# Setup table load, chain steps and two attention steps placed on other queues and engines in a fused attention and stream-mixing kernel

## The chip, the cores and the metric

The kernel runs on one core of a Trainium2 chip. The metric is the device time of one execution in microseconds (us). TensorE (PE in the profile) multiplies, VectorE (DVE) and GpSimd (POOL) do elementwise work, ScalarE (ACT) evaluates functions, and SyncE (SP) only issues transfers. The ACT, SP and POOL programs issue DMAs, and each engine runs its own instructions in order.

## The reference, cut to what matters

The input x is 128 sequences of 64 tokens by 1024 channels, all in float32. Two rank-16 adapters are chosen by an id for each sequence. The middle of the function is this (shortened):

```
h = adapter1(x)                                   # rank 16
q, k, v = h * sign-like vectors, 4 heads of 256
attn = where(causal, sigmoid(4 * q k^T / 16), 0)
x = x + attn @ v
u = adapter2(x)                                   # rank 16
logits = rmsnorm(u) @ [W_res, W_pre, W_post].T + base      # 24 per token
H_res = sinkhorn(logits[:16], 50 iterations, tau=0.1)      # 4x4 per token
H_pre, H_post = softmax(...), softmax(...)
out = x + gated mixing of u's 4 streams by H_res + H_post * ((H_pre . u) @ W_branch)
```

## The kernel before

Two sequences make a pair (128 tokens fill the partitions), four pairs make a group, and there are 16 groups. Setup builds small tables in DRAM: `c_table` multiplies adapter 2's B (`b2_tab`) with adapter 1's A and stores `tab_c`; `l_table` needs adapter 2's A (`a2_tab`, 4 MB, in `cbuf`) and makes `tab_lg`. Both exist on PE (lines 431 to 472) and on ACT (695 to 726).

Then come 32 slots. Slots 0 to 15 handle one group each: in slot b the attention of group b (`magnitude`, `power`, `logarithm`, `minus`, `weight`, `mask`, `attend`, `diag_o`, `keep_o`, `cross`, `u2`), the first products of group b+1 (`xb`, `split`, `turn`, `query`, `score`), and in slots 4 to 13 one or two products for the branch table (`branch`, counts in `BRANCH`). Slots 16 to 31 make the output of one group each (`turn_u`, `final`, `add`).

`mask` multiplies the attention weights by the causal mask. The first half of a group (two pairs, 128x512) goes to POOL (line 1302), the second to DVE (1022). `attend` on PE waits for both. `diag_o` (DVE, 1031) then spreads the attention output from PSUM into a block-diagonal `obd`, with the two masks of `C_MR`; `keep_o` (ACT, 776) copies the same PSUM and waits for `diag_o`; `cross` on PE waits for both.

The Sinkhorn iteration runs beside all of this in four chains of 16 pairs each, written by hand into the order of every engine as ticks m = 0 to 105. Each slot has 12 points (8 from slot 16 on), and `rounds` gives the ticks due at a point: 10.1 ticks a slot, chain c beginning in the middle of slot 4c+4. So chains 0 to 3 begin in slots 4, 8, 12 and 16; two or three overlap from slot 8 to 22. An ordinary tick is a weighing (`k_weigh`, DVE 1089, or POOL 1315 for one chain in slots 12 to 19), a sum (`k_add`, DVE 1096), a logarithm and an exponential (ACT 790, 794). The chain's multipliers lie in PSUM where there is room, otherwise in SBUF. Special ticks are the start (m = 1 to 10), the restart in the middle (52 and 53) and the end (103 to 105). Within a point all engines take the chains in the same order, and the steps of a chain wait for each other by the counters `k_v` and `k_a`.

POOL's order in a slot b from 1 to 15 is: ticks of point 0, `spread_m(b+1)`, points 1 to 3, `spread_c`, point 4, `spread_l`, points 5 and 6, `mask`, point 7, fetch of `m_g`, point 8, fetch of `c_g`, point 9, fetch of `lg_g`, points 10 and 11. The ticks in it are only the weighings of one chain in slots 12 to 15.

Of the kernel before, what the change touches and what calls it, by code (L numbers as in the profile page):

```python
# [33 lines left out]
P = 128  # L34
# [12 lines left out]
CP = 16  # L47
# [5 lines left out]
A_PTS, C_PTS = 12, 8  # L53
PACKED = 8


# [56 lines left out]
def program(nc, io):  # L113
    with ExitStack() as ctx:
# [168 lines left out]
        def _(sp):  # L283
# [33 lines left out]
            for k, w in enumerate(("h_res", "h_pre", "h_post")):  # L317
# [357 lines left out]
        def _(act):  # L675
# [6 lines left out]
            for half in range(2):  # L682
# [4 lines left out]
                          io["w_branch"].rearrange("(k p) c -> p k c", p=P)).then_inc(in_w, 16)  # L687
            act.wait_ge(b_in[1], 256)
            for n in range(2, 4):
                act.wait_ge(x_in[n], 16)  # L690
            for k in range(4):
                act.dma_start(a2_tab[:, 2048 * k:2048 * k + 2048],
                              io["a2c"][:, 2048 * k:2048 * k + 2048]).then_inc(in_a2, 16)

# [221 lines left out]
        def _(dve):  # L916
# [181 lines left out]
            def tick_first(slot, c, m):  # L1098

                p0 = c * CP  # L1100
                if m == 1:
                    dve.wait_ge(k_a[c], 2)
                    dve.tensor_tensor(z24[c], lg_all[:, p0:p0 + CP, :],
                                      bc(rstd[c], 2, [P, CP, 24]), ALU.mult).then_inc(k_v[c], 1)
                    dve.wait_ge(in_h, 64)
                    dve.wait_ge(k_v[c], 1)
                    dve.tensor_tensor(z24[c], z24[c], bc(base24[:, :], 1, [P, CP, 24]), ALU.add
                                      ).then_inc(k_v[c], 1)
# [4 lines left out]
                elif m == 2:  # L1113
# [3 lines left out]
                    dve.wait_ge(k_v[c], 4)  # L1117
                    dve.tensor_tensor(z4(c), z4(c), bc(s4(c), 3, [P, CP, 4, 4]), ALU.subtract
                                      ).then_inc(k_v[c], 1)
                elif m == 3:  # L1120
# [5 lines left out]
                    dve.tensor_reduce(s4(c), t4(c), AX, ALU.add).then_inc(k_sum[c], 1)  # L1126
                    dve.wait_ge(k_v[c], 6)
                    dve.tensor_tensor(z4(c), z4(c), bc(d4(c), 2, [P, CP, 4, 4]), ALU.subtract
                                      ).then_inc(k_v[c], 1)
                elif 4 <= m < 52:  # L1130
# [4 lines left out]
                elif m == 52:  # L1135
                    if not on_pool(slot, c, m):
                        k_weigh(c, HALF - 1, False)
                elif m == 53:
                    dve.wait_ge(k_v[c], 13)
                    dve.wait_ge(k_ln[c], HALF)  # L1140
                    dve.tensor_tensor(z4(c), z4(c),
                                      bc(lcol[c].rearrange("p (t j) -> p t j", j=4), 2,
                                         [P, CP, 4, 4]), ALU.subtract).then_inc(k_v[c], 1)
                elif m == 54:
# [3 lines left out]
                elif 55 <= m < 103:  # L1148
                    if not on_pool(slot, c, m):
                        k_weigh(c, m - 4, (m - 55) % 2 == 1)  # L1150
                elif m == 103:
                    dve.wait_ge(k_uv[c], 2 * HALF - 1)
                    dve.tensor_tensor(t4(c), kr[c].rearrange("p (t i j) -> p t i j", i=4, j=4),
                                      bc(uv_at(c, 2 * HALF - 2).rearrange("p (t i) -> p t i", i=4), 3,
                                         [P, CP, 4, 4]), ALU.mult).then_inc(k_v[c], 1)
                elif m == 104:
                    dve.wait_ge(k_v[c], 16)
                    dve.reciprocal(s4(c), d4(c)).then_inc(k_v[c], 1)
                elif m == 105:
                    dd = d_all[:, p0:p0 + CP, :].rearrange("p t (n w j) -> p t n w j", n=4, w=2)  # L1160
                    dve.wait_ge(k_v[c], 12)
                    dve.tensor_tensor(dd[:, :, :, 1, :],
                                      bc(hp[c][:, :, 4:8], 3, [P, CP, 4, 4]),
                                      bc(hp[c][:, :, 0:4], 2, [P, CP, 4, 4]), ALU.mult
                                      ).then_inc(d_ok[c], 1)

            def tick_last(c, m):
                if 4 <= m < 52:
                    k_add(c, m - 3)
                    if m == 4:  # L1170

                        dve.tensor_reduce(s2(c), zh(c), AX, ALU.max).then_inc(k_v[c], 1)
                        dve.wait_ge(k_v[c], 8)
                        dve.tensor_tensor(h4(c), zh(c), bc(s2(c), 3, [P, CP, 2, 4]), ALU.subtract
                                          ).then_inc(k_v[c], 1)
                    elif m == 6:
                        dve.wait_ge(k_a[c], 5)
                        dve.tensor_reduce(s2(c), h4(c), AX, ALU.add).then_inc(k_v[c], 1)
                    elif m == 7:
                        dve.wait_ge(k_v[c], 10)  # L1180
                        dve.reciprocal(s2(c), s2(c)).then_inc(k_v[c], 1)
                    elif m == 8:
                        dve.wait_ge(k_v[c], 11)
                        dve.tensor_tensor(h4(c), h4(c), bc(s2(c), 3, [P, CP, 2, 4]), ALU.mult
                                          ).then_inc(k_v[c], 1)
                elif m == 52:
                    k_add(c, HALF - 1)

                    dve.tensor_tensor(z4(c), z4(c),
                                      bc(lrow[c].rearrange("p (t i) -> p t i", i=4), 3,  # L1190
                                         [P, CP, 4, 4]), ALU.subtract).then_inc(k_v[c], 1)
                elif 55 <= m < 103:
# [27 lines left out]
            for b in range(NGRP):  # L1220
# [12 lines left out]
                ticks(b, 8, A_PTS)  # L1233
                mask(b)
                ticks(b, 9, A_PTS)
                diag_o(b)
                ticks(b, 10, A_PTS)
# [24 lines left out]
        def _(pool):  # L1262
# [38 lines left out]

            def mask(g):

                u, body = g % 2, g // 2
                pool.wait_ge(s_exp[u], 2 * body + 1)
                v = prob[:, u, 0:2, :].rearrange("p j (h t) -> p (j h) t", h=H)
                pool.tensor_tensor(v, v, bc(con[:, C_CAU:C_CAU + T], 1, [P, 2 * H, T]), ALU.mult  # L1307
                                   ).then_inc(p_ok[u], 1)

            def k_weigh(c, n, row):  # L1310

                if n == 1:
# [6 lines left out]
                                      [P, CP, 4, 4]), ALU.mult).then_inc(k_w[c], 1)  # L1319

            def ticks(slot, k, pts):
                for turn in rounds(slot, k, pts):
                    for c, m in turn:
                        if on_pool(slot, c, m):
# [17 lines left out]
            for b in range(NGRP):  # L1342
                u, body = b % 2, b // 2
                if b == 0:
# [4 lines left out]
                    spread_c(0)  # L1349
                    mask(0)  # L1350
                    pool.wait_ge(tg_out, 144)
# [3 lines left out]
                else:  # L1355
# [139 lines left out]
```

## Time and profile before

| what | value |
| --- | --- |
| median of 3 runs | 696.51 us (695.23 to 697.4) |
| profiled execution, its own time | 695.69 us |
| its span | 693.9 us |
| DVE busy | 460.6 us (66%), 1156 instructions |
| PE busy | 509.7 us (73%) |
| ACT busy | 326.4 us (47%) |
| POOL busy | 241.2 us (35%) |
| DMA | 166.15 MB, mean 239 GB/s |

In the rows below, a timeline row has the start in us, the time from first start to last end, engine, line, operation, out<-in, shapes, how many instructions it merges, and in brackets the engine's idle time before it and what ended it. A row of busy time by stretch has the stretch, its length, then busy us and count of PE, PEld (weight loads), DVE, ACT and POOL, the granted clock of PE as a share of 2.4 GHz, the DMA share and GB/s. A row of groups has the count, busy us, mean ns of one, and idle time before with what ended it.

Busy time counts each record in full; successive DVE or ACT records overlap by about 0.1 us, so the step from one start to the next is what an instruction costs when the engine is full. A slot is taken to end where DVE has made the second copy of `u2` (line 1047), and from slot 16 on with the eighth `add` (1248). By that measure slot 0 ends at 87.5 us, slot 3 at 125.7, slot 7 at 194.7, slot 15 at 383.0, slot 22 at 560.7 and slot 31 at 689.0.

### The profile page before, as it was taken

How to read it: one execution, taken by the hardware profiler on the slowest of the kernel's cores; microseconds unless marked ns; L12 is line 12 of the kernel's file. 1: busy time of each engine (PE TensorE's matmuls, PEld its weight loads, DVE VectorE, ACT ScalarE, POOL GpSimd, SP SyncE). 2: the span in 40 equal slices, each digit the busy share in tenths (PEclk: the TensorE clock that was granted, in tenths of full speed). 3: DMA queues.
4: the chain of work that ended last, by engine and by line, in shares of the span. 5: the costliest groups of instructions: out<-in, count | busy, mean ns of one | idle time of the engine just before them, and what ended most of it. 6: DMA issues, size and time to landing. Idle time of an engine off the chain costs nothing.

```text
span 693.9 us, 14501 instructions
## 1 busy us (share of the span) xinstructions
PE 509.7 (73%) x5004; PEld 352.4 (51%) x5004; DVE 460.6 (66%) x1156; ACT 326.4 (47%) x1120; POOL 241.2 (35%) x275
## 2 busy tenths in 40 slices
PE   3648879678897855774651677577768889999996
PEld 3537757566675644554431443344444555556563
DVE  5201124577768878888897288898888898983332
ACT  0014334366655667667767245555554544431110
POOL 0110265622431330233434622444533134434330
PEclk9959868967767778867755597788899799999998
DMA  7999189888766476440290126367678789999997
GB/s 233 353 362 334 21 276 311 253 279 276 244 216 179 136 242 204 124 131 26 58 339 1 62 92 242 113 222 276 241 269 281 269 281 371 353 400 403 399 407 298
DMA packets 91932, 166.15 MB, mean 239 GB/s; under 512 B 12278, under 2 KB 62211, under 8 KB 90771
## 3 DMA queue, kind: packets, MB, share of 16 engines
q1 hardware_dynamic: 86418, 144.57, 60.2%
q0 software_dynamic: 3872, 9.80, 4.4%
q10 hardware_dynamic: 1568, 10.85, 3.9%
q8 instruction: 40, 0.66, 0.4%
q14 instruction: 34, 0.27, 0.1%
HBM read 124.62 MB, written 44.76 MB: 244 GB/s over the span
## 4 chain that ended last, share of the span: by engine, by line
DVE 40%; PE 20%; ACT 12%; issue 9%; SPq 8%; POOL 5%; DMA 5%; ACTq 0%; DVEq 0%; POOLq 0%
DVE zone L1089 14%; DVE zone L1096 11%; DVE xt L1248 7%; ACT zone L790 5%; PE ps L640 4%; ACT ps L794 4%; SPq L310 3%; DMA cbuf<-tab_t 3%; POOL zone L1315 2%; PE ps L648 2%; PE ps L503 2%; PE ps L559 2%; PE ps L442 2%; SPq L366 2%; PE ps L549 2%
## 5 line engine op out<-in xcount | busy, mean ns | idle before, releaser
L790 ACT ACTIVATE zone<-zone 128x64 f32<-128x64 f32 x396 | 99.2, 251 | 171.5 <-DVE zone L1096 170.9
L640 PE MATMUL ps<-cbuf 128*64 128x256 f32 x1024 | 143.1, 424 | 41.6 <-ACT cbuf L904 20.9
L1096 DVE TENSOR_REDUCE zone<-zone 128x64 f32<-128x256 f32 x388 | 151.6, 414 | 24.4 <-POOL zone L1315 18.6
L1089 DVE TENSOR_TENSOR zone<-zone,ps 128x256 f32<-128x256 f32 x314 | 126.2, 416 | 45.9 <-ACT ps L794 45.1
L640 PEld LDWEIGHTS ps<-cbuf 128*64 128x64 f32 x1024 | 75.5, 150 | 95.3 <-issue 54.2
L1248 DVE TENSOR_TENSOR xt<-xt,ps 128x512 f32<-128x512 f32 x128 | 85.2, 679 | 43.6 <-PE ps L648 40.4
L1402 POOL TENSOR_TENSOR ubuf<-d_all,u_all 128x512 f32<-128x512 f32 x64 | 66.6, 1061 | 66.8 <-PE ps L618 57.0
L503 PE MATMUL ps<-xt,bt 128*32 128x128 f32 x2048 | 81.4, 325 | 6.2 <-DMA bt<-in_bx 3.9
L794 ACT ACTIVATE ps<-zone 128x64 f32<-128x64 f32 x318 | 72.4, 228 | 10.0
L503 PEld LDWEIGHTS ps<-xt,bt 128*32 128x32 f32 x2048 | 69.4, 151 | 13.8 <-DMA bt<-in_bx 4.2
L648 PE MATMUL ps<-av,obd 32*128 32x256 f32 x512 | 75.2, 412 | 0.0
L1315 POOL TENSOR_TENSOR zone<-zone 128x256 f32<-128x256 f32 x62 | 40.0, 644 | 90.4 <-ACT zone L794 89.6
L1307 POOL TENSOR_TENSOR prob<-prob,con 128x512 f32<-128x512 f32 x16 | 20.4, 1275 | 137.0 <-ACT prob L774 137.0
L904 ACT ACTIVATE cbuf<-ps 128x512 f32<-128x512 f32 x64 | 36.5, 585 | 55.7 <-PE ps L618 55.6
L648 PEld LDWEIGHTS ps<-av,obd 32*128 32x128 f32 x512 | 45.5, 192 | 30.9 <-issue 27.2
L575 PE MATMUL ps<-lbd,b2t 128*128 128x160 f32 x32 | 11.3, 444 | 54.6 <-ACT b2t L785 54.6
L618 PE MATMUL ps<-con,ubuf 128*128 128x128 f32 x256 | 39.6, 298 | 13.6 <-POOL ubuf L1402 13.6
L1019 DVE SCALAR_TENSOR_TENSOR prob<-ps,soft 128x512 f32<-128x512 f32 x32 | 21.4, 682 | 35.3 <-ACT soft L768 35.3
L618 PEld LDWEIGHTS ps<-con,ubuf 128*128 128x128 f32 x256 | 29.5, 149 | 26.8 <-POOL ubuf L1402 14.2
L483 PE MATMUL ps<-ubuf,cbuf 128*128 128x256 f32 x128 | 41.3, 479 | 0.0
L575 PEld LDWEIGHTS ps<-lbd,b2t 128*128 128x128 f32 x32 | 6.5, 251 | 59.3 <-ACT b2t L785 58.7
L1389 POOL TENSOR_TENSOR obd<-o_all,con 128x512 f32<-128x512 f32 x16 | 17.1, 1066 | 51.6 <-PE ps L648 50.1
(130 smaller groups left out, 637.5 us busy)
## 6 DMA issues: line engine op xcount, KB each, us to landing
xt<-in_x SPq DMA_DIRECT2D x32, 1024.0 KB, 7.0
xt<-in_xrow SPq DMA_DIRECT2D x32, 1024.0 KB, 7.3
out<-xt SPq DMA_DIRECT2D x32, 1024.0 KB, 6.1
bt<-in_bx SPq DMA_DIRECT2D x256, 64.0 KB
cbuf<-tab_t SPq DMA_DIRECT2D x128, 128.0 KB, 4.0
zone<-in_b2g ACTq DMA_DIRECT2D x2, 2048.0 KB, 12.0
cbuf<-in_a2c ACTq DMA_DIRECT2D x4, 1024.0 KB, 13.4
tab_t<-av SPq DMA_DIRECT2D x8, 512.0 KB
```

What stands on the lines that cost most here:

```text
L483: mm = pe.matmul(ps[:, 3, (j - j0) * HD:(j - j0 + 1) * HD], a2_tab[:, c * D + g * P:c * D + (g + 1) * P], wbr[:, k * HD:(k + 1) * HD], sta ...
L503: mm = pe.matmul(ps[32 * j:32 * j + 32, 0, w * P:(w + 1) * P], bt[:, u, w, 32 * j:32 * j + 32, c], xt[:, u, j, c * P:(c + 1) * P], start=( ...
L618: mm = pe.transpose(ps[:, j % 2, h * P:(h + 1) * P], ubuf[:, j % 2, h * P:(h + 1) * P], ident)
L640: pe.matmul(ps[64 * q:64 * q + 64, 4 + j, h * HD:(h + 1) * HD], ut[:, u, j, n * P + 64 * q:n * P + 64 * q + 64], t2[:, u, 2 * j + q, :], s ...
L648: mm = pe.matmul(ps[:, 4 + j, h * HD:(h + 1) * HD], obd[rows, u, n * P:(n + 1) * P], av[rows, u, n * HD:(n + 1) * HD], start=False, stop=T ...
L790: act.activation((lrow if row else lcol)[c], small[c], ACT.Ln).then_inc(k_ln[c], 1)
L794: act.activation(uv_at(c, n), (lrow if row else lcol)[c], ACT.Exp, scale=-1.0).then_inc(k_uv[c], 1)
L1089: dve.tensor_tensor(t4(c), (kr if row else kc)[c] .rearrange("p (t i j) -> p t i j", i=4, j=4), bc(uv_at(c, n - 1).rearrange("p (t j) -> p ...
L1096: dve.tensor_reduce(s4(c), t4(c), AX, ALU.add).then_inc(k_sum[c], 1)
L1248: dve.tensor_tensor(v, v, ps[:, 4 + j, :], ALU.add).then_inc(f_ok[j], 1)
L1315: pool.tensor_tensor(st[c].rearrange("p (t i j) -> p t i j", i=4, j=4), (kr if row else kc)[c] .rearrange("p (t i j) -> p t i j", i=4, j=4 ...
L1402: pool.tensor_tensor(ubuf[:, b, :].rearrange("p (k r j) -> p k r j", r=R, j=H), bc(d_all[:, pair, :].rearrange("p (k j) -> p k j", j=H), 2 ...
```

## The change

- The four loads of `a2_tab` go from ACT's queue, where they stood behind a wait for all of `load_a(1)`, to SP's queue, right behind the issue of `load_a(1)`. ACT has no wait between its weight loads and `c_table`.
- Of each chain, nine elementwise steps go from DVE to POOL (`k_special`): the two of m = 1, one each of m = 2, 3, 4, 8, the two subtractions of m = 52 and 53, and the product into `d_all`, which also goes from m = 105 to m = 10. The scaling of `z24` stays on DVE, in m = 2.
- From slot 8 on (`EASED`) POOL masks both halves, the second right after point 7 and ahead of its three fetches, and ACT makes `diag_o` as two activations (Copy with a scale for each partition) ahead of `keep_o`.

```diff
+            for k in range(4):                      # SP, behind load_a(1)
+                sp.dma_start(a2_tab[:, 2048 * k:2048 * k + 2048],
+                             io["a2c"][:, 2048 * k:2048 * k + 2048]).then_inc(in_a2, 16)
             sp.wait_ge(avt_made, 2)
             sp.dma_start(tab_av, a1t).then_inc(av_out, 16)
             load_a(2)
...
-            act.wait_ge(b_in[1], 256)
-            for n in range(2, 4):
-                act.wait_ge(x_in[n], 16)
-            for k in range(4):
-                act.dma_start(a2_tab[:, 2048 * k:2048 * k + 2048], ...)
...
+            def diag_o(g):                          # ACT
+                u, body = g % 2, g // 2
+                act.wait_ge(o_mm[u], 4 * body + 4)
+                for q in range(2):
+                    ins = act.activation(
+                        obd[:, u, :].rearrange("p (h q t) -> p h q t", h=H, q=2)[:, :, q, :],
+                        ps[:, 2, 0:256].rearrange("p (h t) -> p h t", h=H), ACT.Copy,
+                        scale=con[:, C_MR + q:C_MR + q + 1])
+                ins.then_inc(obd_ok[u], 1)
...
                 ticks(b, 9, A_PTS)                  # ACT
+                if b >= EASED:
+                    diag_o(b)
                 keep_o(b)
...
-                mask(b)                             # DVE, and diag_o(b) likewise
+                if b < EASED:
+                    mask(b)
...
+            def k_special(c, m):                    # POOL
+                if m == 1:
+                    pool.wait_ge(k_a[c], 2)
+                    pool.tensor_tensor(z24[c], lg_all[...], bc(rstd[c], ...), ALU.mult)
+                    pool.wait_ge(k_v[c], 1)
+                    pool.tensor_tensor(z24[c], z24[c], bc(base24, ...), ALU.add)
+                elif m == 2:                        # waits k_v 4; z - row maximum
+                elif m == 3:                        # waits k_a 3, k_v 6; z - column maximum
+                elif m == 4:                        # waits k_v 8; h - maximum
+                elif m == 8:                        # waits k_v 11; h * 1/sum
+                elif m == 10:                       # waits k_v 12; product into d_all
+                elif m == 52:                       # waits k_uv HALF-1; z - lrow
+                elif m == 53:                       # waits k_v 13, k_ln HALF; z - lcol
...
             def ticks(slot, k, pts):                # POOL
                 for turn in rounds(slot, k, pts):
                     for c, m in turn:
                         ...
+                        k_special(c, m)
...
-                    mask(b)                         # POOL
+                    mask(b, 0)
                 ticks(b, 7, A_PTS)
+                if b >= EASED:
+                    mask(b, 1)
```

## Rows read from the trace of the kernel before

**Rows 1.** Busy time by stretch: slot 10, slot 14, slots 23 to 31.
```profile
240.00:263.40 23.40, 16.42 (x196) 12.20 (x192) 18.41 (x54) 15.21 (x54) 6.45 (x7) 0.78 0.60 190
...
338.10:362.30 24.20, 11.62 (x128) 8.13 (x118) 22.51 (x66) 17.68 (x70) 9.07 (x14) 0.64 0.79 269
...
560.70:689.00 128.30, 120.13 (x968) 75.44 (x968) 80.90 (x160) 36.21 (x111) 47.20 (x46) 1.00 0.98 372
```

**Rows 2.** Timeline of ACT, setup.
```profile
42.37 2.25 ACTq L692 DMA_DIRECT2D cbuf<-in_a2c  x4
44.66 1.21 ACT L701 ACTIVATE cst<-ps 128x256 f32<-128x256 f32 x4 [42.63 <-issue]
```

**Rows 3.** Timeline of PE, setup.
```profile
28.37 3.72 PE L442 MATMUL ps<-zone,o_all 128*128 128x256 f32 x16
45.10 13.64 PE L442 MATMUL ps<-zone,o_all 128*128 128x256 f32 x48 [13.01 <-ACT cst L701]
...
67.25 3.62 PE L454 MATMUL ps<-cbuf,ubuf 128*24 128x256 f32 x61
70.80 7.69 PE L463 MATMUL ps<-cbuf 128*64 128x64 f32 x256
```

**Rows 4.** The loads of `a2_tab` (line 692): issue to landing.
```profile
DMA to landing us min/median/max: 10.0/13.4/17.3
```

**Rows 5.** DMA of 0 to 90 us in 40 slices of 2.25 us.
```profile
GB/s 5 88 240 288 366 358 284 289 383 417 453 419 260 146 349 412 354 296 288 324 384 437 419 415 414 344 355 376 417 267 53 16 7 7 0 21 40 15 155 409
```

**Rows 6.** Timeline of SP's queue, setup.
```profile
42.16 23.55 SPq L310 DMA_DIRECT2D bt<-in_bx  x16
79.71 0.38 SPq L328 DMA_DIRECT2D tab_lg<-av  x1
```

**Rows 7.** Busy time by stretch, setup.
```profile
34.20:51.20 17.00, 6.10 (x14) 4.88 (x15) 0.00 (x0) 2.36 (x7) 3.09 (x3) 0.50 1.03 361
51.20:81.90 30.70, 25.99 (x525) 23.12 (x523) 4.71 (x17) 11.55 (x32) 3.80 (x4) 1.00 0.58 207
```

**Rows 8.** Groups by line and shape.
```profile
L1315 POOL TENSOR_TENSOR zone<-zone 128x256 f32<-128x256 f32 x62 | 40.0, 644 | 90.4 <-ACT zone L794 89.6
...
L1307 POOL TENSOR_TENSOR prob<-prob,con 128x512 f32<-128x512 f32 x16 | 20.4, 1275 | 137.0 <-ACT prob L774 137.0
...
L780 ACT ACTIVATE o_all<-ps 128x256 f32<-128x256 f32 x16 | 6.1, 382 | 15.5 <-DVE obd L1035 15.2 <-issue 0.2
```

**Rows 9.** Timeline of slot 10, `branch` to the tick after `diag_o`.
```profile
254.40 3.73 PE L483 MATMUL ps<-ubuf,cbuf 128*128 128x256 f32 x8
...
259.28 0.69 DVE L1035 TENSOR_TENSOR obd<-ps,con 128x512 f32<-128x512 f32 x1 [2.37 <-PE ps L549]
...
259.89 0.74 DVE L1089 TENSOR_TENSOR zone<-zone,ps 128x256 f32<-128x256 f32 x2
...
260.99 0.26 ACT L790 ACTIVATE zone<-zone 128x64 f32<-128x64 f32 x1 [0.54 <-DVE zone L1096]
```

**Rows 10.** Timeline of POOL, slots 12 and 14.
```profile
299.25 0.97 POOL L1267 DMA_INDIRECT m_g<-tab_m,idx  x1
...
353.13 0.64 POOL L1315 TENSOR_TENSOR zone<-zone 128x256 f32<-128x256 f32 x1
```

**Rows 11.** Timeline of DVE, slots 4, 8, 9, 12 and 14.
```profile
132.90 2.44 DVE L1103 TENSOR_TENSOR zone<-lg_all,zone 128x384 f32<-128x384 f32 x1 [0.67 <-ACT zone L812]
...
208.74 2.40 DVE L1118 TENSOR_TENSOR zone<-zone 128x256 f32<-128x256 f32 x1
...
236.74 0.61 DVE L1141 TENSOR_TENSOR zone<-zone 128x256 f32<-128x256 f32 x1
...
300.09 0.56 DVE L1103 TENSOR_TENSOR zone<-lg_all,zone 128x384 f32<-128x384 f32 x1 [0.34 <-ACT zone L812]
...
354.29 1.06 DVE L1096 TENSOR_REDUCE zone<-zone 128x64 f32<-128x256 f32 x3
```

**Rows 12.** Timeline of ACT, slot 12: the matrix of chain 2.
```profile
308.57 0.66 ACT L799 ACTIVATE zone<-zone 128x256 f32<-128x256 f32 x1
```

More of the change, by code:

```diff
@@ L54 @@
 PACKED = 8
+EASED = 8
 BRANCH = [0] * 4 + [1] * 4 + [2] * 6 + [0] * 2
@@ L687, in _ @@
                           io["w_branch"].rearrange("(k p) c -> p k c", p=P)).then_inc(in_w, 16)
-            act.wait_ge(b_in[1], 256)
-            for n in range(2, 4):
-                act.wait_ge(x_in[n], 16)
-            for k in range(4):
-                act.dma_start(a2_tab[:, 2048 * k:2048 * k + 2048],
-                              io["a2c"][:, 2048 * k:2048 * k + 2048]).then_inc(in_a2, 16)
             def c_table():
@@ L1100, in tick_first @@
                 p0 = c * CP
[L1101 to L1108, printed above, removed]
+                if m == 2:
                     dve.wait_ge(k_v[c], 2)
@@ L1112, in tick_first @@
                                       ).then_inc(k_v[c], 1)
-                elif m == 2:
                     dve.wait_ge(k_v[c], 3)
                     dve.tensor_reduce(s4(c), z4(c), AX, ALU.max).then_inc(k_v[c], 1)
-                    dve.wait_ge(k_v[c], 4)
-                    dve.tensor_tensor(z4(c), z4(c), bc(s4(c), 3, [P, CP, 4, 4]), ALU.subtract
-                                      ).then_inc(k_v[c], 1)
                 elif m == 3:
@@ L1126, in tick_first @@
                     dve.tensor_reduce(s4(c), t4(c), AX, ALU.add).then_inc(k_sum[c], 1)
-                    dve.wait_ge(k_v[c], 6)
-                    dve.tensor_tensor(z4(c), z4(c), bc(d4(c), 2, [P, CP, 4, 4]), ALU.subtract
-                                      ).then_inc(k_v[c], 1)
                 elif 4 <= m < 52:
@@ L1137, in tick_first @@
                         k_weigh(c, HALF - 1, False)
[L1138 to L1143, printed above, removed]
                 elif m == 54:
@@ L1158, in tick_first @@
                     dve.reciprocal(s4(c), d4(c)).then_inc(k_v[c], 1)
[L1159 to L1165, printed above, removed]
             def tick_last(c, m):
@@ L1170, in tick_last @@
                     if m == 4:
+                        dve.wait_ge(k_v[c], 7)
                         dve.tensor_reduce(s2(c), zh(c), AX, ALU.max).then_inc(k_v[c], 1)
-                        dve.wait_ge(k_v[c], 8)
-                        dve.tensor_tensor(h4(c), zh(c), bc(s2(c), 3, [P, CP, 2, 4]), ALU.subtract
-                                          ).then_inc(k_v[c], 1)
                     elif m == 6:
@@ L1181, in tick_last @@
                         dve.reciprocal(s2(c), s2(c)).then_inc(k_v[c], 1)
[L1182 to L1185, printed above, removed]
                 elif m == 52:
                     k_add(c, HALF - 1)
-                    dve.tensor_tensor(z4(c), z4(c),
-                                      bc(lrow[c].rearrange("p (t i) -> p t i", i=4), 3,
-                                         [P, CP, 4, 4]), ALU.subtract).then_inc(k_v[c], 1)
                 elif 55 <= m < 103:
@@ L1233, in _ @@
                 ticks(b, 8, A_PTS)
-                mask(b)
+                if b < EASED:
+                    mask(b)
                 ticks(b, 9, A_PTS)
-                diag_o(b)
+                if b < EASED:
+                    diag_o(b)
                 ticks(b, 10, A_PTS)
@@ L1300, in spread_l, with mask @@
                                    bc(m4, 2, [P, 4, NLG]), ALU.mult).then_inc(bdl_ok[u], 1)
-            def mask(g):
+            def mask(g, k):
                 u, body = g % 2, g // 2
-                pool.wait_ge(s_exp[u], 2 * body + 1)
-                v = prob[:, u, 0:2, :].rearrange("p j (h t) -> p (j h) t", h=H)
+                pool.wait_ge(s_exp[u], 2 * body + k + 1)
+                v = prob[:, u, 2 * k:2 * k + 2, :].rearrange("p j (h t) -> p (j h) t", h=H)
                 pool.tensor_tensor(v, v, bc(con[:, C_CAU:C_CAU + T], 1, [P, 2 * H, T]), ALU.mult
@@ L1319, in k_weigh @@
                                       [P, CP, 4, 4]), ALU.mult).then_inc(k_w[c], 1)
+            def k_special(c, m):
+                p0 = c * CP
+                z = zz[c].rearrange("p (t i j) -> p t i j", i=4, j=4)
+                h = hp[c].rearrange("p t (w j) -> p t w j", w=2)
+                s = hsum[c].rearrange("p (t w) -> p t w", w=2)
+                if m == 1:
+                    pool.wait_ge(k_a[c], 2)
+                    pool.tensor_tensor(z24[c], lg_all[:, p0:p0 + CP, :],
+                                       bc(rstd[c], 2, [P, CP, 24]), ALU.mult).then_inc(k_v[c], 1)
+                    pool.wait_ge(in_h, 64)
+                    pool.wait_ge(k_v[c], 1)
+                    pool.tensor_tensor(z24[c], z24[c], bc(base24[:, :], 1, [P, CP, 24]), ALU.add
+                                       ).then_inc(k_v[c], 1)
+                elif m == 2:
+                    pool.wait_ge(k_v[c], 4)
+                    pool.tensor_tensor(z, z, bc(small[c].rearrange("p (t i) -> p t i", i=4), 3,
+                                                [P, CP, 4, 4]), ALU.subtract).then_inc(k_v[c], 1)
+                elif m == 3:
+                    pool.wait_ge(k_a[c], 3)
+                    pool.wait_ge(k_v[c], 6)
+                    pool.tensor_tensor(z, z, bc(dif[c].rearrange("p (t j) -> p t j", j=4), 2,
+                                                [P, CP, 4, 4]), ALU.subtract).then_inc(k_v[c], 1)
+                elif m == 4:
+                    pool.wait_ge(k_v[c], 8)
+                    pool.tensor_tensor(h, z24[c][:, :, 16:24].rearrange("p t (w j) -> p t w j", w=2),
+                                       bc(s, 3, [P, CP, 2, 4]), ALU.subtract).then_inc(k_v[c], 1)
+                elif m == 8:
+                    pool.wait_ge(k_v[c], 11)
+                    pool.tensor_tensor(h, h, bc(s, 3, [P, CP, 2, 4]), ALU.mult
+                                       ).then_inc(k_v[c], 1)
+                elif m == 10:
+                    dd = d_all[:, p0:p0 + CP, :].rearrange("p t (n w j) -> p t n w j", n=4, w=2)
+                    pool.wait_ge(k_v[c], 12)
+                    pool.tensor_tensor(dd[:, :, :, 1, :],
+                                       bc(hp[c][:, :, 4:8], 3, [P, CP, 4, 4]),
+                                       bc(hp[c][:, :, 0:4], 2, [P, CP, 4, 4]), ALU.mult
+                                       ).then_inc(d_ok[c], 1)
+                elif m == 52:
+                    pool.wait_ge(k_uv[c], HALF - 1)
+                    pool.tensor_tensor(z, z, bc(lrow[c].rearrange("p (t i) -> p t i", i=4), 3,
+                                                [P, CP, 4, 4]), ALU.subtract).then_inc(k_v[c], 1)
+                elif m == 53:
+                    pool.wait_ge(k_v[c], 13)
+                    pool.wait_ge(k_ln[c], HALF)
+                    pool.tensor_tensor(z, z, bc(lcol[c].rearrange("p (t j) -> p t j", j=4), 2,
+                                                [P, CP, 4, 4]), ALU.subtract).then_inc(k_v[c], 1)
@@ L1349, in _ @@
                     spread_c(0)
-                    mask(0)
+                    mask(0, 0)
                     pool.wait_ge(tg_out, 144)
```

## The prediction

> **What bounds the kernel now.** I read first the busy time by stretch, then the timelines where it left a question. There are three regimes. In setup no engine is full: ACT waits 42.63 us before its first eviction of `c_table` [rows 2], PE stops for 13.01 us on that eviction [rows 3], and the transfers run at 350 to 450 GB/s from 18 us on, apart from two dips near 30 us, and die away after 67 us [rows 5]. In slots 8 to 22 it is the chains: DVE is busy for 18.41 of 23.40 us in slot 10 and 22.51 of 24.20 in slot 14 [rows 1]. From slot 23 to the end PE (120.13 of 128.30 us) and the transfers (share 0.98) are full [rows 1], and DVE work that goes away there gives nothing. So the sum is made of setup and slots 4 to 22, and what they give carries through: everything later starts from counters, not from a clock.
>
> **Setup.** Before, ACT issues the `a2_tab` loads at 42.37, when `load_a(1)` has landed; the last, issued 42.37 + 2.25 less 0.5 = 44.1, lands 17.3 us later, at 61.4 [rows 2, 4]. ACT's first eviction comes at 44.66 [rows 2]; PE, idle until then, runs the first of the remaining products at a granted clock of 0.50, the lower level [rows 7], and does the sixteen in 13.64 us, to 58.74 [rows 3]. After the change the first four go at 28.37 in 3.72 us, 0.93 each; sixteen follow one another in 14.2 us, to 42.6. So `c_table` is 16 us earlier. That is not yet a gain, since `l_table` needs `a2_tab`. Ahead of its landing stand the rest of `load_a(1)`, to about 44 us, 4.2 MB of `a2_tab`, and `tab_c`'s 2.1 MB store, which now runs at 36 to 49 us. With about 5.5 MB left at 44 and 0.41 MB/us [rows 5] the tables land at 57.5; bounds are 54 (the store out of the way) and 61.4 (nothing gained, the bytes being the same). What PE has between `c_table` and `l_table` took 8.5 us (58.74 to 67.25 [rows 3]) and ends near 51, so PE idles some 6 us. `l_table` cost 3.62 + 7.69 = 11.3 us at clock 1.00 [rows 3, 7]. After the idle stretch before 45.10 PE ran six more us at 0.50 [rows 7]; the same here costs 3 us (bounds 0 and 6). So `l_table` ends at 57.5 + 0.5 + 11.3 + 3.2 = 72.5, against 78.5: **6.0 us**, bounds 1 and 11. SP's issues of `load_a(2)` ended at 65.7 [rows 6]; the bytes ahead of them in all queues are the same, so they end there again, before the 73.7 us where `tab_lg` (79.71 before) is wanted. `tab_av` and `load_a(2)` are now behind four more transfers, but nothing wants them before slot 1.
>
> The Trainium skill (DMA: Bandwidth & Descriptors, Queues, rings and completion order) says that each transfer engine takes turns between queues, packet by packet. By it the move from ACT's queue to SP's takes from `a2_tab` its turn beside `load_a` and puts it behind it; no run here yet shows what that costs.
>
> **Chain starts.** In slot 4 the first step of m = 1 on DVE took 2.44 us and in slot 12 only 0.56 [rows 11]; in slot 8 the step of m = 2, a smaller one, took 2.40. These long ones lie over POOL's fetches and spreads. On POOL the steps have no row: by 128x256 at 644 ns and 128x512 at 1275 [rows 8] I take 0.85 us for 384 columns, 0.65 for 256. In slot 4 POOL is free: m = 1 is done 1.8 us after 132.9, not 3.2, the mask on DVE is no longer behind it, and m = 3 ends about 1.3 us earlier: **1.3 us**. In slots 8 and 12 POOL has first `mask(b, 1)` and the `m_g` fetch, then m = 1, a fetch, m = 2, a fetch, m = 3. In slot 12 the fetch stood at 299.25 [rows 10]; now the second mask comes first (its weights are ready at 300.6), to 301.9, then the fetch, to 303.2, and m = 1, to 305.05. DVE, which began m = 1 at 300.09 and was through 1.5 us later, stands at its scaling until then, and with it the other two chains. The matrix on ACT goes from 308.57 [rows 12] to about 309.95: a loss of **1.4 us**. Slot 8 is the same but had the 2.40 us step, so it loses **0.3**. In slot 16 POOL is free at m = 1; DVE issues 2.2 us less, of which 0.9 goes to a weighing that must wait for POOL. With 0.7 for slots 17 to 22 that gives **1.7** (bounds 0 and 4).
>
> The first row of [rows 11] is where a rule can be weighed. The Trainium skill (SBUF — State Buffer, SBUF: two separate sides) says that a DVE instruction with two SBUF inputs and a GpSimd instruction lock each other out for a whole instruction. By that rule every POOL step added blocks such DVE work for up to 0.85 us; the trace agrees in kind (2.44 against 0.56), and with the masks and starts together it would take 3 us more from the sum.
>
> **Restarts (m = 52, 53).** In slot 9 the second subtraction stood at 236.74 on DVE [rows 11]. On POOL it is behind the mask (to 233.55), the subtraction of m = 52 and three fetches of 1.0 us and their gaps [rows 10]: it ends at 238.3 and the matrix starts 1.0 us later. In slot 13 the same and one chain's weighing is behind it: 1.05 us. **2.0 us lost**. The restarts of chains 2 and 3, in slots 17 and 21, are within the 1.7.
>
> **Masks and `diag_o`, slots 8 to 15.** DVE loses two steps of 0.61 us (259.28 to 259.89 [rows 9]), but slot 10 shows what they are worth: after `split` PE does `turn`, `query` and a `branch` of 3.73 us before `attend`, and DVE stands 2.37 us for it. The mask lay under that wait, so its removal gives nothing in slots 8 to 13. `diag_o` on ACT: two activations and the copy, 0.27 us from start to start in such a pair (records 0.38 [rows 8]), let the next logarithm start 0.97 us after `attend`, while DVE has already done the round; before it was 1.71 (259.28 to 260.99 [rows 9]). Gain 0.75 in slots 10 and 11: **1.5 us**; in 8, 9, 12, 13 it is inside the sums above. In slots 14 and 15 there is no `branch`, and DVE is full, but chain 2's weighing at point 8 is behind the second mask: in slot 14 it goes from 353.13 [rows 10] to 355.7, and DVE's third sum with it from 354.9 [rows 11] to 356.3. Mask and `diag_o` give back 1.2, and one chain end 0.3 (the `d_all` product). Net a loss of **0.3** in slot 14 and **1.0** in slot 15.
>
> **Sum.** Gains 6.0 + 1.3 + 1.5 + 1.7 = 10.5; losses 0.3 + 1.4 + 2.0 + 0.3 + 1.0 = 5.0. Net 5.5 us from the profiled execution's 695.69 (span 693.9 and 1.8 around it): 690.2. It lies 0.8 under the median, so 691.0.
>
> **Rivals.**
> - *The chains pay in full.* If POOL keeps ahead and the waits close, each of slots 8 to 15 gives 1.2 less 0.5 that ACT adds, and the nine steps give their 3.3 us for each of chains 1 to 3: 5.6 + 9.9, with setup and slot 4 some 7.3: 674. Half of the slot share is nearer, since the 2.37 us wait in slot 10 is in its way: 680. For it speaks DVE at 22.51 of 24.20 us in slot 14 [rows 1]. Chance 0.2.
> - *The table arrives no earlier.* The bytes are the same and the transfers were full [rows 5]; then 6.0 is 0 to 1.5, and the total is 696. Chance 0.17.
> - *POOL becomes what the chains wait for* (the slower side). One 1.27 us mask, fetches of 1.0 to 1.3 us and the steps stand in one queue between points 7 and 11, and DVE, in order, stands behind each. It decides from a loss of 10.5 us over slots 8 to 15, 1.3 us a slot (I count 5.0 in all); at 1.9 a slot, 15, the time is 701. Against it: POOL is busy 6.45 of 23.40 us in slot 10 [rows 1]. Chance 0.13.
> - *The forecast*, 691, own range 686 to 694.5: 0.5.
>
> **How the numbers follow.** Within 0.3%, or 2.1 us, a measurement cannot tell the kernel from no change: 694.4 to 698.6. Faster: 0.48 of the forecast, 0.2, and 0.03 of the late table: 0.71. Same: 0.02, 0.13 and a little of the POOL case: 0.16. Slower: 0.13. The range 679 to 699 takes in the first rival's nearer half, the second whole and the milder half of the third.
>
> **What would show it.** `c_table`'s evictions from 29 to 43 us; `l_table`'s first product at 57 to 58 and its last at 72 to 73, with the clock at 0.50 where it begins. Slot 4 shorter by 1.3 us. In slots 8 and 12 DVE is idle ahead of its scaling, released by POOL; in slots 13 to 15 the sums (L1096) wait for POOL after a second mask. In slots 10 and 11 DVE no longer waits for `attend` and ACT does. Slots 23 to 31 as long as before, 128 us. It is wrong if the tables land near 61, if the slots 12 to 15 lose over 2 us each, or if slots 8 to 11 shorten by more than 1 us each.

## The result and the profile after

The changed kernel takes 692.50 us in the median of 10 runs (690.02 to 694.60) against 696.24 us for the kernel before on the same chip: ratio 0.9942, 95% interval 0.9916 to 0.9968. Measured again later, beside its parts, it gave 0.9962 (0.9923 to 1.0001). The forecast was 691.0 us, 5.5 less than the median before; measured are 4.0 us less (2.2 to 5.8), and 2.7 in the second comparison, whose interval just takes in no change.

The time did not go where the trade of engines says it should. Busy time of slots 8 to 15, kernel before (window, length, PE, PEld, DVE, ACT, POOL, PEclk, DMA share, GB/s):

```profile
194.70:383.00 188.30, 118.24 (x1275) 88.30 (x1267) 155.85 (x433) 128.47 (x460) 60.47 (x76) 0.72 0.47 148
```

The same eight slots, changed kernel:

```profile
188.90:381.60 192.70, 120.41 (x1275) 89.95 (x1267) 138.32 (x400) 134.48 (x476) 81.60 (x102) 0.70 0.45 144
```

DVE does 17.5 us less there, POOL 21.1 and ACT 6.0 us more, and the stretch is 4.4 us longer.

**Setup** went as forecast. PE's timeline, changed kernel:

```profile
29.51 14.08 PE L446 MATMUL ps<-zone,o_all 128*128 128x256 f32 x64
...
58.28 5.70 PE L458 MATMUL ps<-cbuf,ubuf 128*24 128x256 f32 x64 [4.91 <-DMA cbuf<-in_a2c]
63.90 7.68 PE L467 MATMUL ps<-cbuf 128*64 128x64 f32 x256
```

ACT's, with the first of the sixteen evictions that were held up at 44.66 [rows 2]:

```profile
30.68 0.38 ACT L699 ACTIVATE cst<-ps 128x256 f32<-128x256 f32 x1 [28.65 <-PE ps L446]
```

And its `a2_tab` loads (line 326), issue to landing:

```profile
L326 SPq DMA_DIRECT2D cbuf<-in_a2c x4: 491/628/824, 40.2 to 42.1; - x4
...
DMA to landing us min/median/max: 6.8/12.5/16.1
```

`c_table` runs through from 29.51 to 43.6 without the 13.01 us stop of [rows 3]. The tables land at 58.2 (42.1 + 16.1; 57.5 forecast), and `l_table`'s last product ends at 71.6 (72.5 forecast, 78.5 before). PE begins `l_table` after an idle 4.91 us, and its granted clock is the lower level, 0.51, from 52.0 to 62.5:

```profile
52.00:62.50 10.50, 5.54 (x59) 2.92 (x62) 2.34 (x14) 0.00 (x0) 2.54 (x3) 0.51 1.02 414
```

**Slot 8**, where chain 1 begins: POOL's queue and DVE behind it, changed kernel.

```profile
200.62 1.26 POOL L1282 TENSOR_TENSOR prob<-prob,con 128x512 f32<-128x512 f32 x1 [1.10 <-ACT prob L772]
202.03 0.98 POOL L1242 DMA_INDIRECT m_g<-tab_m,idx  x1
203.03 0.85 POOL L1304 TENSOR_TENSOR zone<-lg_all,zone 128x384 f32<-128x384 f32 x1
204.02 1.00 POOL L1308 TENSOR_TENSOR zone<-zone,base 128x384 f32<-128x384 f32 x1
...
205.05 0.29 DVE L1114 TENSOR_SCALAR zone<-zone 128x256 f32<-128x256 f32 x1 [5.21 <-POOL zone L1308]
```

The second mask waits for its weights, the fetch stands behind it, the two steps of m = 1 behind that, and DVE is idle for 5.21 us ahead of its scaling. Slot 12 is the same with 3.32 us:

```profile
294.61 1.27 POOL L1282 TENSOR_TENSOR prob<-prob,con 128x512 f32<-128x512 f32 x1 [1.54 <-ACT prob L772]
...
299.04 0.29 DVE L1114 TENSOR_SCALAR zone<-zone 128x256 f32<-128x256 f32 x1 [3.32 <-POOL zone L1308]
```

**Slot 14**: the weighing that stood at 353.13 [rows 10], 15.0 us after the slot's start, now starts 17.5 us after it (351.60 less 334.1), and DVE's third sum 18.2 us after it, to the tenth where the forecast had it (356.3 less 338.1):

```profile
350.38 1.26 POOL L1282 TENSOR_TENSOR prob<-prob,con 128x512 f32<-128x512 f32 x1 [1.27 <-ACT prob L772]
351.60 0.64 POOL L1290 TENSOR_TENSOR zone<-zone 128x256 f32<-128x256 f32 x1
...
352.27 0.42 DVE L1106 TENSOR_REDUCE zone<-zone 128x64 f32<-128x256 f32 x1 [1.32 <-POOL zone L1290]
```

**Slot 4** was to be 1.3 us shorter and was 3.1 us longer in this profile. Its chain start is shorter; what is longer lies before it. PE at the slot's start:

```profile
119.22 3.65 PE L507 MATMUL ps<-xt,bt 128*32 128x128 f32 x64 [2.56 <-DMA bt<-in_bx]
```

and in the kernel before:

```profile
125.19 1.99 PE L503 MATMUL ps<-xt,bt 128*32 128x128 f32 x64
```

PE waits 2.56 us for the group's load and then needs 3.65 us, not 1.99, for the same 64 products. The experiments show that this comes and goes whether or not the change is there.

### The profile page after: what moved, and what is told of

It reads as the page before. It is cut to its first block, busy times and chain, and to the rows that moved or that the text cites. A ratio compares the mean times of both kernels' runs of the same rounds, so it can differ in the third digit from the quotient of the medians.

```text
span 691.9 us, 14512 instructions
## 1 busy us (share of the span) xinstructions
PE 515.0 (74%) x5004; PEld 355.6 (51%) x5004; DVE 434.7 (63%) x1104; ACT 332.8 (48%) x1136; POOL 273.4 (40%) x319
## 4 chain that ended last, share of the span: by engine, by line
DVE 32%; PE 17%; SPq 13%; ACT 13%; issue 9%; POOL 9%; DMA 6%; DVEq 0%; POOLq 0%; ACTq 0%
DVE zone L1099 12%; DVE zone L1106 10%; SPq L311 7%; DVE xt L1223 6%; PE ps L644 6%; ACT zone L798 5%; ACT ps L802 4%; PE ps L652 3%; DMA cbuf<-tab_t 3%; POOL zone L1290 3%; DMA cbuf<-in_a2c 2%; SPq L370 2%; POOL prob L1282 1%; DVE prob L1029 1%; SPq L294 1%
## 5 line engine op out<-in xcount | busy, mean ns | idle before, releaser
L507 PEld LDWEIGHTS ps<-xt,bt 128*32 128x32 f32 x2048 | 69.4, 150 | 18.2 <-DMA bt<-in_bx 8.2
L652 PE MATMUL ps<-av,obd 32*128 32x256 f32 x512 | 77.6, 423 | 0.0
L1282 POOL TENSOR_TENSOR prob<-prob,con 128x512 f32<-128x512 f32 x24 | 30.6, 1274 | 117.7 <-ACT prob L772 117.7
L622 PE MATMUL ps<-con,ubuf 128*128 128x128 f32 x256 | 43.1, 316 | 15.1 <-POOL ubuf L1428 15.1
L622 PEld LDWEIGHTS ps<-con,ubuf 128*128 128x128 f32 x256 | 32.1, 159 | 29.5 <-POOL ubuf L1428 16.4
L563 PE MATMUL ps<-cbd,obd 128*128 128x64 f32 x128 | 25.9, 369 | 16.7 <-ACT obd L778 11.5
L563 PEld LDWEIGHTS ps<-cbd,obd 128*128 128x128 f32 x128 | 23.6, 276 | 25.3 <-ACT obd L778 16.2
```

The lines of the kernel that those rows point to most:

```text
L507: mm = pe.matmul(ps[32 * j:32 * j + 32, 0, w * P:(w + 1) * P], bt[:, u, w, 32 * j:32 * j + 32, c], xt[:, u, j, c * P:(c + 1) * P], start=( ...
L563: pe.matmul(ps[:, 2, 256:320], obd[:, u, h * P:(h + 1) * P], cbd[:, u, h, :], start=(h == 0), stop=False)
L622: mm = pe.transpose(ps[:, j % 2, h * P:(h + 1) * P], ubuf[:, j % 2, h * P:(h + 1) * P], ident)
L652: mm = pe.matmul(ps[:, 4 + j, h * HD:(h + 1) * HD], obd[rows, u, n * P:(n + 1) * P], av[rows, u, n * HD:(n + 1) * HD], start=False, stop=T ...
```

## The experiments

Each kernel was timed in five rounds against the kernel before on the same chip, and profiled once. "Slots 8 to 15" below is the end of slot 15 less that of slot 7. In e1, e3 and e4 the scaling of `z24` stands in m = 2, as in the changed kernel; slots 8 and 12 of e1 are as long as before to 0.01 us.

**e1_setup**: of the change only this part.

```
+            for k in range(4):
+                sp.dma_start(a2_tab[...], io["a2c"][...]).then_inc(in_a2, 16)     # SP, behind load_a(1)
-            act.wait_ge(b_in[1], 256)                                             # and ACT's waits and loads
```

> Only the a2_tab loads are moved to SP; masks, spreading and chain steps are as before. In the changed kernel slots 0 to 3 gave 8.6 us and slot 4 took 3.1 us back although its chain start was 1.3 us shorter. Theory A: what slot 4 takes back comes from setup itself (PE gets ahead of load_a(5), waits 2.6 us for it and then runs at the lower clock). Then slots 0 to 3 give 8 to 8.6 us here too, slot 4 is 4 to 4.5 us longer than before, and the kernel ends 3.5 to 4.5 us earlier: about 692. Theory B: slot 4 is long because the chain's steps went to POOL. Then slot 4 is as long as before (17.4 us) and the kernel ends 7.5 to 8.5 us earlier: about 688.

Measured 691.48 us, ratio 0.9893 (0.9859 to 0.9928), about 7.5 us. Slots 0 to 3 gave 8.0 us and slot 4 was 17.0 us long. By this profile theory A fell; the next ones show that B is wrong too.

**e2_steps**: of the change only `k_special` on POOL (both masks and `diag_o` where they were). The steps are nine for each chain; the ten in the text below is a miscount.

> Only the ten steps of each chain are moved to POOL; setup, masks and spreading are as before. By my ledger: slot 4 1.3 us shorter, slot 9 and 13 1.0 us longer, slot 12 0.3 to 1.4 longer, slots 16 and 17 3.2 shorter together (that is what the changed kernel showed there), so 1.5 us earlier in all, about 694.7. The rival, chains that pay in full, has this part give 3.3 us for each of chains 1 to 3: 686. The other rival, POOL as what the chains wait for, has it later by 1 us or more, since even without a second mask the fetches stand ahead of the steps.

Measured 691.75 us, ratio 0.9862 (0.9816 to 0.9909), about 9.6 us: far more than my 1.5. Slot 8 is 2.2 us shorter, 12 and 13 1.6 and 0.9, 16 and 17 2.4 together, 21 0.6: 7.2 us over slots 8 to 22. The whole profile is only 2.4 us shorter, since slots 4 and 23, of which more below, were 2.7 and 2.5 longer. The first rival, with 3.3 us for each of three chains, had the size of this part alone nearly right.

**e3_mask_spread** and **e4_spread**: both masks on POOL and `diag_o` on ACT in slots 8 to 15; then `diag_o` alone.

> Only slots 8 to 15 are changed: both masks on POOL, attention output spread by ACT; setup and chain steps are as before. By my ledger slots 10 and 11 give 0.75 each, 8 and 9 about as much, slot 12 0, slot 14 and 15 lose 0.3 and 1.0 (the changed kernel showed 0.9 and 1.8): within 1 us of no change, 695.2 to 697. If the chains pay in full for DVE's two steps, each of the eight slots gives 0.7: 690.6. If the second mask makes the chains wait in each slot, it is later by 2 us or more.

> As e3_mask_spread, but the second mask stays on DVE: only the spreading goes to ACT in slots 8 to 15. If the losses of slots 14 and 15 come from the second mask in front of chain 2's weighings on POOL, they are gone here, and each slot gives 0.4 to 0.75: 3 to 5 us earlier, 691.5 to 693.5. If they come from ACT (two activations ahead of the logarithms), slots 14 and 15 are as long as in e3_mask_spread.

Measured 700.78 us, 1.0033 (1.0006 to 1.0059), and 698.80 us, 1.0007 (0.9980 to 1.0033). Spreading on ACT is worth nothing that can be told in the time. With the second mask slots 14 and 15 are 0.9 and 1.3 us longer than without, 12 and 13 0.9 and 1.1. Slot 4 was 20.1, 21.5 and 21.0 us long in e2, e3 and e4, none of which touches setup, and in two of them the steps are still on DVE. What they share with the first profile of the changed kernel is the wait for the load. Waits of PE (us in total, times, longest) from 100 to 135 us, in e3_mask_spread:

```profile
PE ps L509 <- DMA bt<-in_bx: 3.2, 2, 2.9
```

The kernel before has no such row there. In the fourteen profiles of this study the wait is 1.5 us or more in seven, with slot 4 at 19.9 to 21.5 us, and at most 0.3 us in seven, with slot 4 at 16.2 to 17.6. The profile of the kernel before is of the second sort, the first one of the changed kernel of the first.

**The changed kernel again, and three others beside it.**

> The changed kernel itself, beside its parts. The parts measured alone were 0.9893 (setup), 0.9862 (chain steps on POOL) and 1.0033 (masks and spreading), product 0.9790. If the parts add up, this run gives 0.979. Theory: they don't, because in the whole kernel the second mask stands on POOL ahead of the chain's first steps in slots 8, 12 and of the restart in 13 (those slots were 2.1, 2.4 and 2.2 us longer than with the steps alone). Then it gives 0.988 to 0.994, as the first comparison (0.9942). Slot 4 was 17.0 to 17.4 us in two profiles and 20.1 to 21.5 in four, whatever was changed: if it is chance, this profile may show either.

Measured 694.74 us, 0.9962 (0.9923 to 1.0001). The three parts multiply to 0.979, so 1.7% of 698 us, some 12 us, is lost in putting them together. Slot 4 is 16.2 us this time, 1.2 shorter than before: near the forecast's 1.3. In the other four profiles that have the chain steps on POOL and no late load it is 0.7, 0.9 and 1.1 shorter (e9, e5, e6) and 0.3 longer (e7).

**e5_second_mask_back**: the changed kernel but for

```
-                if b >= EASED:
-                    mask(b, 1)          # POOL, behind point 7
+                mask(b)                 # DVE, behind point 8, in every slot
```

> The changed kernel with only the second mask of slots 8 to 15 back on DVE; ACT still spreads the attention output. Theory: the second mask costs 2.1 + 2.4 + 2.2 us in slots 8, 12 and 13 and 0.9 + 1.3 in slots 14 and 15, so this kernel is 8 to 9 us faster than the changed one, ratio to the kernel before 0.978 to 0.982. Rival: the slots of the parts differ by chance (loads, clock), and the mask is worth its 0.6 us of DVE in each slot: then this kernel is as the changed one or slower.

Measured 684.93 us, 0.9823 (0.9764 to 0.9882; one run far off, at 2070 us, is left out): 9.8 us faster than the changed kernel on the same chip. Slots 8 to 15 are 184.1 us against 194.1 in the changed kernel's second profile: 2.1 us in slot 8, 1.3 in 9, 0 in 10 and 11, 2.6 in 12, 1.9 in 13, 0.9 in 14 and 1.2 in 15. Slot 8 in this kernel:

```profile
197.63 0.98 POOL L1294 DMA_INDIRECT m_g<-tab_m,idx  x1
198.64 0.84 POOL L1356 TENSOR_TENSOR zone<-lg_all,zone 128x384 f32<-128x384 f32 x1
199.62 1.27 POOL L1360 TENSOR_TENSOR zone<-zone,base 128x384 f32<-128x384 f32 x1
...
198.55 1.48 DVE L1044 TENSOR_TENSOR prob<-prob,con 128x512 f32<-128x512 f32 x1 [1.19 <-ACT prob L777]
...
200.93 0.29 DVE L1129 TENSOR_SCALAR zone<-zone 128x256 f32<-128x256 f32 x1 [0.56 <-POOL zone L1360]
```

The mask on DVE lies beside the steps on POOL, and the scaling waits 0.56 us in place of 5.21.

**e6_setup_steps**: as e5, and `diag_o` back on DVE.

> Setup and chain steps changed, masks and spreading as in the kernel before. If both parts pay as they did alone, 0.9893 x 0.9862 = 0.9756. Spreading alone measured nothing (1.0007), so theory has this within 0.3% of the kernel with only the second mask back. If the spreading pays once the steps are away, it is slower than that one by 0.3 to 0.5%.

Measured 684.33 us, 0.9824 (0.9771 to 0.9876), the same as e5, and not the 0.9756 of the two parts multiplied. The three intervals together leave about 0.8% of room, so the missing 0.7% (some 5 us) may be noise; if it is real, 5 of the 12 us above are lost between setup and the steps, without any mask.

**e7_late_copies**: e6, and in SP's loop

```
-                if g % 2 == 1:
-                    n = (g - 3) // 2 * 10
+                if g >= 9:
+                    n = (g - 9) * 10
```

> As e6_setup_steps, and the seven copies into tab_t2 are issued in turns 9 to 15 of SP's loop in place of turns 3, 5, 7 to 15, so that none stands ahead of load_a(4) to load_a(8). Theory: in slot 4 PE waits 2 to 3 us for load_a(5) in most executions and runs its next products at the lower clock; without the first copy those loads come 2 to 3 us sooner, slot 4 is 17 us, and the kernel 2 to 3 us faster than e6_setup_steps. Rival: the loads are late for their own bytes, or the later copies delay others; no difference.

Measured 686.54 us, 0.9861 (0.9809 to 0.9913). This profile has no wait of PE for that load (1.7 us of idle before the same products have no releaser that the profile shows, and slot 4 is 17.6 us long), but neither have six others with the copies where they were, and the kernel is not faster than e6. The copies are not shown to be the cause, and what decides when the load is late stays open.

**e8_mask_in_10_11** and **e9_mask_behind_steps**: the second mask on POOL only in slots 10 and 11; then in all eight, but behind the fetch of `m_g` and the chain work of point 8.

> The changed kernel with the second mask on POOL only in slots 10 and 11, where no chain starts, restarts or weighs on POOL; DVE has it in the other slots. Theory (the mask costs by what stands behind it in POOL's queue): slots 10 and 11 as in e5_second_mask_back (22.45 and 22.53 us), total within 0.3% of it, ratio 0.980 to 0.985. Rival (the mask costs because it takes 1.27 us on POOL in place of 0.68 on DVE, so attend is later): these two slots are each 0.6 us or more longer. Third, the prediction's: with the mask away DVE is free for 0.6 us and the slots are shorter.

> The changed kernel with POOL's second mask moved in its queue behind the fetch and the chain work of point 8; the mask itself stays on POOL in all eight slots. Theory: the loss is its place. Then slots 8 and 12 come back to about 20.8 and 25.4 us (22.9 and 27.7 in the changed kernel), 14 and 15 to about 24.2 and 21, slot 13 may stay at 27.4 if it hangs on point 9, and the kernel gives 0.984 to 0.989. Rival: POOL's time as such or the later attend (its mask is now 1.2 to 1.9 us later) is what costs: then slots 8 to 15 are as long as in the changed kernel or longer, ratio 0.995 or more.

Measured 685.13 us, 0.9836 (0.9792 to 0.9879), and 686.75 us, 0.9865 (0.9822 to 0.9909). In e8 slots 10 and 11 are 22.7 and 21.2 us (22.5 and 22.5 in e5): no cost. The 1.1 us less is no gain that can be told, since the two profiles of the changed kernel differ by 1.2 us in the same two slots. In e9 slots 8 to 15 are 186.3 us: of the 10.0 us the place in the queue explains 7.8. Part of what is left is seen in slot 8, POOL and DVE:

```profile
199.87 1.27 POOL L1334 TENSOR_TENSOR prob<-prob,con 128x512 f32<-128x512 f32 x1
...
199.95 1.33 DVE L1129 TENSOR_SCALAR zone<-zone 128x256 f32<-128x256 f32 x1 [2.84 <-POOL zone L1360]
```

The scaling beside POOL's mask takes 1.33 us, and 0.29 where it has no such neighbour. The Trainium skill (SBUF — State Buffer, SBUF: two separate sides) has DVE instructions in a mode with two ports, or with two SBUF inputs, and GpSimd's lock each other out; the trace agrees, and here in both sorts (e5's mask, with two SBUF inputs, took 1.48 us beside POOL's step, 0.68 alone). Such a step can lose more than what is left of one neighbour: the 2.44 us in slot 4 of the kernel before [rows 11] lasted from 132.90 to 135.34, while POOL ran a fetch and three spreads back to back from 132.33 to 135.66.

**e10_own_queue**: e6, with ACT issuing the loads behind `c_table`'s first store.

```
+                    if n == 7:
+                        for k in range(4):
+                            act.dma_start(a2_tab[...], io["a2c"][...]).then_inc(in_a2, 16)
```

> As e6_setup_steps, but ACT issues the four a2_tab loads on its own queue, without a wait, behind the store of the first half of c_table, at about 37.6 us (before: 42.4 on ACT; changed: 40.2 on SP, behind load_a(1)). Theory (the bytes decide when the tables land): they land at 56 to 58.5, l_table's last product is at 70 to 72 us as in the changed kernel, total within 0.3% of e6_setup_steps. Rival (a queue of their own takes turns with load_a(1)): they land by 52, xb(1) is later by some us, and l_table's last product is 3 us or more sooner unless xb(1) has taken over.

Measured 689.20 us, 0.9875 (0.9825 to 0.9925): neither what the theory nor what the rival said. The loads of line 710, issue to landing, and then PE's timeline behind them:

```profile
L710 ACTq DMA_DIRECT2D cbuf<-in_a2c x4: 450/715/1107, 41.2 to 43.4; - x4
...
DMA to landing us min/median/max: 10.7/16.6/19.5
```

```profile
63.05 5.32 PE L460 MATMUL ps<-cbuf,ubuf 128*24 128x256 f32 x64 [5.67 <-DMA cbuf<-in_a2c]
```

The same loads in e6_setup_steps (line 331):

```profile
L331 SPq DMA_DIRECT2D cbuf<-in_a2c x4: 432/436/701, 38.6 to 40.0; - x4
...
DMA to landing us min/median/max: 5.3/11.0/18.1
```

The two executions can be compared: `c_table` began at 33.16 us here and at 33.41 in e6. (In the fourteen profiles it begins at 27.7 to 33.6 us, for a cause I have not found, so the issues here came at 41.2 and not at 37.6.) The last load, issued 3.4 us later than in e6, landed 4.8 us later, at 62.9 against 58.1; `l_table`'s last product ended at 76.0 against 72.0. In the nine profiles with the loads on SP's queue they land at 57.0 to 59.1. So a queue of its own did not bring the tables sooner. Beside them run `load_a(2)`'s loads, which SP began to issue at 40.6. By the Trainium skill (DMA: Bandwidth & Descriptors, Queues, rings and completion order) queues take turns, which fits: on SP's queue `load_a(2)` stands behind the tables, on ACT's it shares with them. With one profile, and later issues in it, this is a reading, not a proof.

**e11_fetches_last**: e6, the three fetches of a slot behind points 8, 9 and 10 in POOL's order, and ACT spreading in slots 10 to 12.

```
+                for n in (8, 9, 10):
+                    ticks(b, n, A_PTS)
                 if b + 3 < NGRP:
                     ...
                     fetch(m_g, tab_m, b + 3, 0, m_in)
-                ticks(b, 8, A_PTS)              # and the ticks of 9 and 10 likewise
                 ...
```

> From e6_setup_steps (0.9824): the three fetches of each slot stand behind the chain work of points 8, 9 and 10 in POOL's queue, not between them, and ACT spreads the attention output in slots 10 to 12. Theory (a chain step on POOL costs by what stands ahead of it): slots 4, 8 and 12 each shorten by 1 to 2.5 us, slots 9 and 13 by up to 1, slots 10 to 12 by 1.3 together for the spreading; 5 to 8 us in all, ratio 0.971 to 0.976. Rival (DVE's own work and the chain's order are now the limit, POOL no longer): within 0.3% of e6_setup_steps, 0.980 to 0.985.

Measured 684.97 us, 0.9785 (0.9738 to 0.9832): 14 to 15 us faster than the kernel before, and like e5, e6 and e8 over 1% faster than the changed kernel; from these the intervals do not tell it. Slots 8 and 9 are 0.6 us shorter each than in e6, slot 12 is 1.1 us longer. The 5 to 8 us did not come; the 0.9785 lies between what the theory and the rival said. With the second mask gone the fetches cost little.

## Why the prediction was right, point by point

Terms of the forecast, and both profiles of the changed kernel less that of before, in us:

| Slots | Forecast | First | Second |
|---|---|---|---|
| 0 (setup) | -6.0 | -7.3 | -7.2 |
| 1 to 3 | 0 | -1.3 | -0.5 |
| 4 | -1.3 | +3.1 | -1.2 |
| 5 to 7 | 0 | -0.3 | +0.6 |
| 8 | +0.3 | -0.1 | -0.1 |
| 9 and 13 | +2.05 | +2.3 | +2.4 |
| 10 and 11 | -1.5 | -1.2 | 0.0 |
| 12 | +1.4 | +0.7 | +0.7 |
| 14 and 15 | +1.3 | +2.7 | +2.7 |
| 16 to 22 | -1.7 | -3.6 | -2.8 |
| 23 | 0 | +1.5 | +2.5 |
| 24 to 31 | 0 | +1.4 | +0.8 |
| sum | -5.5 | -2.1 | -2.0 |

- **Setup** held with its mechanism and the landing within 0.7 us. It gave 1.3 us more: the last product ended 0.9 us sooner than forecast, and 0.4 came behind it. The term too large was the lower clock, taken as 3 us (3.2 in the sum): `l_table` took 13.3 us against 11.3, so 2.0. The work also shows what bound `l_table`: before, its table had landed at 61.4 and PE came to it at 67.25, behind `c_table`; after, `c_table` ends 15.1 us earlier and PE waits for the landing. Alone this part gives 7.5 us. Two readings in the working were wrong and change nothing: [rows 5] also falls to 288 to 324 GB/s from 38 to 45 us, and the 13.64 us are twelve of `c_table`'s sixteen products (48 of 64 multiplications).
- **Slot 4** held in the second profile (1.2 us). In the first the late load covered it. I had reckoned the loads behind setup as punctual; in half of the profiles they are not.
- **Slots 8, 9, 12 and 13** held in sum (2.9 and 3.0 against 3.75). DVE stands at its scaling, as forecast, in slot 8 for 5.21 us.
- **Slots 14 and 15** held in mechanism and were half in size. The step mis-sized is what mask and `diag_o` give back, taken as 1.2 us a slot: the spreading alone gives 0.0 in slot 14 and loses 0.5 in slot 15.
- **Slots 10 and 11** gave 1.2 us in one profile and nothing in the other, against 1.5. They can be read only together: e1, which changes nothing there, has slot 10 1.1 us shorter and slot 11 0.8 longer. The two pairs of profiles that differ in the spreading alone (e4 and the kernel before, e5 and e6) give 1.1 and 1.0 us for both slots. The mask's removal is worth nothing there that can be told (e8).
- **Slots 16 to 22** gave 3.6 and 2.8 against 1.7, within the bounds of 0 to 4. Slots 16 and 17 gave 3.2 and 2.3, slot 21 0.4 and 0.5.
- **Slots 23 to 31** were put at nothing, and the sign "as long as before, 128 us" failed: they take 131.1 and 131.6 us. Half of it or more is slot 23; see below. Its cause is not shown.
- **The rivals.** "The chains pay in full" is what the chain steps would do if alone (9.6 us): my sum priced only their places behind the mask, and never asked what the steps give without it. "POOL becomes what the chains wait for" is the mechanism of slots 8 to 15 and costs 10.0 us against e5. Against the kernel before, the eight slots lose only 4.4 and 5.7 us (3.55 in my terms), under the 10.5 at which it decides, because the steps give 4.2 in the same slots (188.3 to 184.1 in e2). So these slots came near one by one, but as a net of larger terms than the working named.
- **The total** is near in part by luck. Setup and slots 16 to 22 gave 3.2 and 2.3 us more than forecast; slots 14, 15 and 23 to 31 took 4.2 and 4.7 more. Both profiles are only about 2 us shorter than the one before, while the medians give 4.0 and 2.7.

## What to carry to other kernels

Price a move to a helper engine by its place in that engine's queue: list what stands ahead, when that is ready, and who waits behind. The same 1.27 us mask cost nothing that can be told in slots 10 and 11, where nothing of the chains stood behind it, and 0.9 to 2.6 us in the six slots where a chain's step or weighing did. And weigh the parts of a change against each other: here two good parts (0.989 and 0.986) and one that measures +0.3% alone made 0.994 to 0.996 together, and leaving the third out gives 0.982.

## What the hardware showed beyond that

Two equal waits of PE were followed by different clocks, at a cost of 0 or 2.5 us. Slot 23 begins with PE idle for an ACT copy. PE's timeline there in the kernel before, in e4_spread and in e6_setup_steps:

```profile
561.24 1.95 PE L640 MATMUL ps<-cbuf 128*64 128x256 f32 x16 [2.52 <-ACT cbuf L904]
...
561.53 3.29 PE L646 MATMUL ps<-cbuf 128*64 128x256 f32 x16 [3.93 <-ACT cbuf L922]
...
546.06 3.68 PE L649 MATMUL ps<-cbuf 128*64 128x256 f32 x16 [3.95 <-ACT cbuf L919]
```

and the busy time of the slot in the same three (PEclk third from the end):

```profile
560.70:576.40 15.70, 14.10 (x112) 8.86 (x112) 14.23 (x32) 6.83 (x25) 8.20 (x8) 1.00 0.89 319
...
561.00:576.70 15.70, 15.17 (x112) 9.50 (x112) 14.23 (x32) 6.84 (x25) 7.77 (x8) 0.90 0.89 319
...
545.50:563.70 18.20, 17.64 (x110) 11.00 (x112) 14.00 (x32) 6.86 (x25) 7.39 (x8) 0.74 0.83 295
```

After an idle 2.52 us the clock stayed at 1.00. After 3.93 and 3.95 us the mean granted clock of the slot is 0.90 in one and 0.74 in the other, and the slot 15.7 and 18.2 us long. Of the fourteen profiles the wait is 2.3 or 2.5 us in two (the kernel before and e11; slot 23 takes 15.8 and 15.4 us), 3.6 in three (the first of the changed kernel, e8 and e9; 17.2) and 3.9 in nine, of which e3 and e4 take 15.8 us and seven take 18.1 to 18.5.

Whether this is chance or comes with the change is not shown. The three kernels that have neither the new setup nor the chain steps on POOL take 15.8 us; of the eleven profiles with one or both, ten take 17.2 or more. Slot 4's load is chance, as far as the runs tell, and moves that slot by 2 to 5 us; slot 23 moves by up to 2.5. Each is as large as half of the change's whole effect or more, so a single profile can show it for or against a change.
